# Mixture-of-experts block: routing weights spread once per group of 16 experts and kept in SBUF

## What was changed

The rows of the expert weights are permuted on the host, so that each block of 128 hidden rows holds 8 rows of each of 16 experts; 11 consecutive blocks share one such group of experts. The expanded routing weights are then the same for 11 blocks. TensorE expands four times a chunk instead of 44, ScalarE copies each of the four results from PSUM to an SBUF tile `w_x`, and the multiplication in `hidden` reads `w_x` instead of a PSUM bank. The block loops of ScalarE, VectorE and TensorE are unrolled over the 44 blocks of a chunk; GpSimd's are not. The matrix of ones shrinks from 44 to 4 tiles.

```diff
@@ -41,6 +41,10 @@
 PICKED = -3.0e38
 ROUTED_SCALE = 2.5
 RU = 4
+SE = 16
+SR = 128 // SE
+SB = EI // SR
+NS = NE // SE
 
 
 CHAIN_FIRST, CHAIN_INNER = 4, 27
@@ -82,7 +86,7 @@
         bq_s, bk_s = sb("bq_s", [128, 1], F32), sb("bk_s", [128, 1], F32)
         bv_s, bo_s = sb("bv_s", [128, D], F32), sb("bo_s", [128, 128], F32)
         gb_s = sb("gb_s", [128, NE], F32)
-        onehot_s = sb("onehot_s", [128, RR * 128], F16)
+        onehot_s = sb("onehot_s", [128, NS, 128], F16)
 
         sel_s = sb("sel_s", [128, 4, 4, 128], F16)
         q_sel, k_sel = (sel_s[:, 0], sel_s[:, 1]), (sel_s[:, 2], sel_s[:, 3])
@@ -93,6 +97,7 @@
         x2t_hi = sb("x2t_hi", [128, NC * CT], F16)
         x2t_lo = sb("x2t_lo", [128, NC * CT], F16)
         rwt = sb("rwt", [128, NC * CT], F16)
+        w_x = sb("w_x", [128, NS, CT], F32)
 
 
         x_in, c_in = sb("x_in", [128, CB, D], F32), sb("c_in", [128, CB, D], F32)
@@ -191,7 +196,7 @@
         s_gl, s_es = sem("gate_logits"), sem("gate_exp")
         s_rw, s_rwt, s_rwc = sem("routing_ready"), sem("routing_transposed"), sem("routing_copied")
         s_g, s_u = sem("gate_ready"), sem("up_ready")
-        s_rwe = sem("routing_expanded")
+        s_rwe, s_wx = sem("routing_expanded"), sem("routing_tile_ready")
         s_sg, s_gup = sem("silu_ready"), sem("gate_times_up")
         s_h, s_hh, s_hl = sem("hidden_ready"), sem("hidden_high"), sem("hidden_low")
         s_d = sem("down_done")
@@ -251,7 +256,7 @@
             for dst, src in ((wo_s[:, :], wo), (gw_s[:, :], gate_w)):
                 sp.dma_start(dst, src).then_inc(s_const, 16)
             sp.dma_start(sel_s[:, :, :, :], sel).then_inc(s_sel, 16)
-            sp.dma_start(onehot_s[:, :], onehot).then_inc(s_oh, 16)
+            sp.dma_start(onehot_s[:, :, :], onehot).then_inc(s_oh, 16)
             for k in range(WB):
                 sp.dma_start(w_in[:, k, :], w_all[:, k * PC:(k + 1) * PC]).then_inc(s_w[k], 16)
 
@@ -598,42 +603,45 @@
                 wait(act, s_d, n - 1)
                 a.activation(h_hi[:, k % 2, :], h_f[:, k % 2, :], ACT.Copy).then_inc(s_hh, 1)
 
+            def spread(c, q):
+                wait(act, s_rwe, NS * c + q + 1)
+                wait(act, s_h, (c - 1) * RB + RS + SB * (q + 1))
+                a.activation(w_x[:, q, :], bank(4 + q % 2), ACT.Copy).then_inc(s_wx, 1)
+
             def y_copy(c):
                 wait(act, s_d, RB * (c + 1))
                 wait(act, s_yt, c)
                 a.activation(y_s[:, :], bank(6), ACT.Copy).then_inc(s_yc, 1)
 
-            def turn_of_blocks(first):
-
-                for k in range(RU):
-                    silu(first + k, k)
-                    high(first + (k - 1), k + 1)
-
-
             silu(0, 0)
             silu(1, 1)
             high(0, 0)
-            for k in range(2 * RU):
-                silu(RS + k, k)
-                if k == 4:
+            spread(0, 0)
+            for r in range(RR):
+                silu(RS + r, r)
+                if r == 4:
                     exp_gate(NC - 1, TAIL)
-                high(RS + k - 1, k + 1)
-                if k == 2:
+                high(RS + r - 1, r + 1)
+                if r == 2:
                     copy_x2t(NC - 1, TAIL)
                     high_x2t(NC - 1, tail("x2t") + 1, TAIL)
-            with act.Fori(2, RR // RU) as turn:
-                turn_of_blocks(turn * RU + RS)
+                if r % SB == 3 and r // SB + 1 < NS:
+                    spread(0, r // SB + 1)
             copy_rwt(NC - 1, TAIL)
 
             with act.Fori(1, NC) as c:
                 n = c * RB
                 silu(n, 0)
                 high(n - 1, 1)
+                spread(c, 0)
                 silu(n + 1, 1)
                 high(n, 0)
                 y_copy(c - 1)
-                with act.Fori(0, RR // RU) as turn:
-                    turn_of_blocks(n + turn * RU + RS)
+                for r in range(RR):
+                    silu(n + (RS + r), r)
+                    high(n + (RS + r - 1), r + 1)
+                    if r % SB == 3 and r // SB + 1 < NS:
+                        spread(c, r // SB + 1)
             high(NC * RB - 1, 1)
             y_copy(NC - 1)
 
@@ -865,8 +873,10 @@
                 if routed is None:
                     v.tensor_copy(h_f[:, k % 2, :], gu[:, k % 2, :]).then_inc(s_h, 1)
                 else:
-                    dve.wait_ge(s_rwe, routed + 1)
-                    v.tensor_tensor(h_f[:, k % 2, :], gu[:, k % 2, :], bank(4 + k % 2), ALU.mult).then_inc(s_h, 1)
+                    c, r = routed
+                    if r % SB == 0:
+                        wait(dve, s_wx, NS * c + r // SB + 1)
+                    v.tensor_tensor(h_f[:, k % 2, :], gu[:, k % 2, :], w_x[:, r // SB, :], ALU.mult).then_inc(s_h, 1)
 
             def output(c):
                 wait(dve, s_yt, c + 1)
@@ -874,9 +884,9 @@
                 v.tensor_tensor(o_st[:, :, :].rearrange("p b d -> p (b d)"), x2_chunk(c), bank(7),
                                 ALU.add).then_inc(s_fin, 1)
 
-            def block(c, r, k):
-                gate_up(c * RB + r + (RS + k), k)
-                hidden(c * RB + r + (RS + k), k, c * RR + r + k)
+            def block(c, r):
+                gate_up(c * RB + (RS + r), r)
+                hidden(c * RB + (RS + r), r, (c, r))
 
             def shared_blocks(c):
                 for k in range(RS):
@@ -887,11 +897,10 @@
             shared_blocks(0)
             residual(NC - 1, TAIL)
             x2_moments(NC - 1, tail("wo") + 1, TAIL)
-            block(0, 0, 0)
+            block(0, 0)
             norm_x2(NC - 1)
-            TURNS = 6
-            for r in range(1, TURNS * RU):
-                block(0, r, 0) if r % 2 == 0 else block(0, r - 1, 1)
+            for r in range(1, RR):
+                block(0, r)
                 if r == 6:
                     expert_scores(NC - 1, tail("gate") + 1, TAIL)
                 if r == 9:
@@ -906,15 +915,11 @@
                 if r == 19:
                     sum_weights()
                     weigh_experts()
-            with dve.Fori(TURNS, RR // RU) as turn:
-                for k in range(RU):
-                    block(0, turn * RU, k)
 
             with dve.Fori(1, NC) as c:
                 shared_blocks(c)
-                with dve.Fori(0, RR // RU) as turn:
-                    for k in range(RU):
-                        block(c, turn * RU, k)
+                for r in range(RR):
+                    block(c, r)
                 output(c - 1)
             output(NC - 1)
 
@@ -1177,10 +1182,10 @@
                 split_product(bank(k % 2), bass.ds(block * 128, 128), a, b, True, True).then_inc(s_g, 1)
                 split_product(bank(2 + k % 2), bass.ds(WC + block * 128, 128), a, b, True, True).then_inc(s_u, 1)
 
-            def expand(n, c, k, block):
-
-                wait(pe, s_h, n - 1)
-                t.matmul(bank(4 + k % 2), onehot_s[:, bass.ds(block * 128, 128)], rwt[:, bass.ds(c * CT, CT)],
+            def expand(c, q):
+
+                wait(pe, s_wx, NS * c + q - 1)
+                t.matmul(bank(4 + q % 2), onehot_s[:, q, :], rwt[:, bass.ds(c * CT, CT)],
                          start=True, stop=True).then_inc(s_rwe, 1)
 
             def down(n, k, block, start=False, stop=False):
@@ -1195,35 +1200,26 @@
                     ins = t.transpose(bank(7)[:, b * 128:(b + 1) * 128], y_s[:, b * 128:(b + 1) * 128], ident)
                 ins.then_inc(s_yt, 1)
 
-            def first_turn(c, k):
+            def routed(c, r):
                 n = c * RB
-                gate_and_up(n + RS + k, c, k, k)
-                expand(n + RS + k, c, k, k)
-                if k == 0:
+                gate_and_up(n + (RS + r), c, r, r)
+                if r % SB == 2 and r // SB + 1 < NS:
+                    expand(c, r // SB + 1)
+                if r == 0:
                     wait(pe, s_yc, c)
-                down(n + k, k, RR + k if k < RS else k - RS, start=k == 0)
-
-            def turns(c):
-                n = c * RB
-                with pe.Fori(1, RR // RU) as turn:
-                    r = turn * RU
-                    for k in range(RU):
-                        gate_and_up(n + r + (RS + k), c, k, r + k)
-                        expand(n + r + (RS + k), c, k, r + k)
-                        down(n + r + k, k, r + (k - RS))
-
+                down(n + r, r, RR + r if r < RS else r - RS, start=r == 0)
 
 
             gate_and_up(0, 0, 0, RR)
             gate_and_up(1, 0, 1, RR + 1)
             attention_out(NC - 1, tail("wo"), TAIL)
-            for k in range(RU):
-                first_turn(0, k)
-                if k == 2:
+            expand(0, 0)
+            for r in range(RR):
+                routed(0, r)
+                if r == 2:
                     x2_transpose(NC - 1, tail("x2t"), TAIL)
-                if k == 3:
+                if r == 3:
                     gate(tail("gate"), TAIL)
-            turns(0)
             routing_transpose(NC - 1, tail("rwt"), TAIL)
```

(17 more changed lines are left out.)

## What the kernel has to compute

```python
def _mlp(x, gw, uw, dw):
    return jax.nn.silu(x @ gw.T) * (x @ uw.T) @ dw.T
x = hidden_states.reshape(B * S, H)          # 4096 x 128
rw = _route(x, gate_w, gate_bias)            # 4096 x 64, 8 nonzero in a row
expert_out = jax.vmap(lambda gw_, uw_, dw_: _mlp(x, gw_, uw_, dw_))(Wg, Wu, Wd)
routed = jnp.einsum('eth,te->th', expert_out, rw)
shared = _mlp(x, Sg, Su, Sd)
out = (routed + shared).reshape(B, S, H)
```

## Where the time went without the edit

| | |
|---|---|
| median of 3 runs | 1210.25 us (1203.51 to 1210.58) |
| the profiled execution | 1207.5 us, its span 1205.7 us |
| busy share of the span | PE 93%, VectorE 65%, ScalarE 49%, GpSimd 47% |
| granted clock, 460 us to 1100 us | 1.00 |
| engine shares of the chain that ended last | PE 84%, VectorE 9%, issue 4% |

### Profiler output for the unedited kernel

One profiled execution on the slowest core, in us unless ns is written; L12 is line 12 of the kernel. 1 busy time (PEld: TensorE's weight loads), 2 busy tenths in 40 slices (PEclk: granted clock), 3 DMA queues, 4 the chain that ended last, 5 costly groups with the idle time before them and its releaser, 6 DMA issues.

```text
span 1205.7 us, 28981 instructions
## 1 busy us (share of the span) xinstructions
PE 1123.0 (93%) x8464; PEld 560.4 (46%) x8464; DVE 788.0 (65%) x1520; ACT 591.0 (49%) x1013; POOL 561.6 (47%) x545
## 2 busy tenths in 40 slices
PE   6988888888887899999999999999999999999998
PEld 3555555555564334444444444444444444444443
DVE  3467778677676786666666666666666666666665
ACT  3444544444433545555555555555555555555554
POOL 5144244243310455555555555555555555555554
PEclk8998999898897999999999999999999999999999
DMA  4011221121100000000000000000000000000000
GB/s 162 20 53 40 55 57 41 54 57 26 33 2 1 1 0 0 1 0 0 9 0 0 0 9 0 0 9 0 0 9 0 0 0 9 0 0 9 0 0 17
DMA packets 25705, 20.30 MB, mean 17 GB/s; under 512 B 2000, under 2 KB 25424, under 8 KB 25552
## 3 DMA queue, kind: packets, MB, share of 16 engines
q1 hardware_dynamic: 25680, 19.96, 5.7%
HBM read 17.86 MB, written 2.10 MB: 17 GB/s over the span
## 4 chain that ended last, share of the span: by engine, by line
PE 84%; DVE 9%; issue 4%; ACT 2%; POOL 1%; DVEq 0%; ACTq 0%; POOLq 0%
PE ps L1168 20%; PE ps L1170 19%; PE ps L1169 19%; PE ps L1041 6%; PE ps L1183 6%; PE ps L993 2%; PE ps L1020 2%; PE ps L1027 1%; PE ps L990 1%; DVE score L739 1%; PE ps L958 1%; DVE sum_r L708 1%; PE ps L1005 1%; PE ps L946 1%; PE ps L960 1%
## 5 line engine op out<-in xcount | busy, mean ns | idle before, releaser
L422 POOL TENSOR_TENSOR k_st<-p_s,q_st 128x512 f16<-128x512 f32 x368 | 426.7, 1160 | 403.2 <-ACT q_st L599 386.2
L594 ACT ACTIVATE p_s<-ps 128x512 f32<-128x512 f32 x368 | 219.7, 597 | 381.1 <-PE ps L1170 380.7
L860 DVE TENSOR_TENSOR p_s<-p_s,ps 128x512 f32<-128x512 f32 x368 | 253.0, 688 | 220.7 <-PE ps L1170 150.0
L1168 PE MATMUL ps<-x2t_hi,w_hi 128*128 (+1 forms) x736 | 279.9, 380 | 1.8 <-ACT rwt L528 1.2
L869 DVE TENSOR_TENSOR p_s<-p_s,ps 128x512 f32<-128x512 f32 x352 | 242.2, 688 | 60.1 <-DVE p_s L860 39.7
L1169 PE MATMUL ps<-x2t_lo,w_hi 128*128 (+1 forms) x736 | 279.2, 379 | 0.0
L1170 PE MATMUL ps<-x2t_hi,w_lo 128*128 (+1 forms) x736 | 279.2, 379 | 0.0
L599 ACT ACTIVATE q_st<-p_s 128x512 f16<-128x512 f32 x368 | 228.9, 622 | 11.0 <-DVE p_s L869 9.1
L1168 PE MATMUL ps<-q_st,w_hi 128*128 128x512 f16 x368 | 139.6, 379 | 7.5 <-POOL k_st L422 6.7
L1170 PE MATMUL ps<-q_st,w_lo 128*128 128x512 f16 x368 | 139.5, 379 | 0.0
L1169 PE MATMUL ps<-k_st,w_hi 128*128 128x512 f16 x368 | 139.5, 379 | 0.0
(11 more groups left out here) (128 smaller groups left out, 1087.0 us busy)
## 6 DMA issues: line engine op xcount, KB each, us to landing
w_in<-w_all_dram SPq DMA_DIRECT2D x48, 184.0 KB, 2.4
x_in<-x_dram SPq DMA_DIRECT2D x8, 256.0 KB, 3.3
c_in<-ctx_dram SPq DMA_DIRECT2D x8, 256.0 KB, 3.7
m_in<-mask_dram SPq DMA_DIRECT2D x8, 256.0 KB, 2.8
out_dram<-xn SPq DMA_DIRECT2D x8, 256.0 KB, 2.3
onehot_s<-onehot_dram SPq DMA_DIRECT2D x1, 1408.0 KB, 10.2
sel_s<-sel_dram SPq DMA_DIRECT2D x1, 512.0 KB, 7.2
cst<-consts_dram SPq DMA_DIRECT2D x1, 98.0 KB, 3.3
```

The lines of the kernel that those rows point to most:

```text
L422: g.tensor_tensor(h_lo[:, k % 2, :], h_f[:, k % 2, :], h_hi[:, k % 2, :], ALU.subtract).then_inc(s_hl, 1)
L594: a.activation(sg[:, k % 2, :], bank(k % 2), ACT.Silu).then_inc(s_sg, 1)
L860: v.tensor_tensor(gu[:, k % 2, :], sg[:, k % 2, :], bank(2 + k % 2), ALU.mult).then_inc(s_gup, 1)
L1168: t.matmul(out, w_hi[:, w_at], a, start=start, stop=False)
```

## Measured

The kernel now needs 3.8% more time.

The changed kernel takes 1255.47 us (median of 4 runs, 1251.59 to 1258.08) against 1210.41 us before: ratio 1.0375, 95% interval 1.0316 to 1.0434. It is 45 us slower, with 320 matmuls fewer. The profiled execution has a span of 1256.3 us; before, 1205.7 us.

The account below looks back on a forecast made before the run. VectorE's multiply and GpSimd's subtraction taking turns were to stretch each block from TensorE's 2.16 us to 2.4: 352 x (2.4 - 2.16) = 84 us more than 1210, given as 1292 us, range 1220 to 1375.

Parts of the forecast that it names:

- the two operations cannot run together: Expert phase: VectorE's multiply with two SBUF inputs and GpSimd's subtraction take turns; slower by over 1% was given 0.82.
- TensorE fed would save 69 us: Expert phase: 320 of 352 expansions removed at 0.216 us each save 69 us if TensorE stays fed.
- The price of the conflict: Expert phase: taking turns lengthens a block from 2.16 to 2.4 us (estimate 2.25 to 2.6), 84 us over 352 blocks.
- full series: Multiply, high half and low half one after another with handovers: 0.69 + 0.62 + 1.16 + about 0.3 = 2.8 us a block.
- The slack: Path from products through multiply, high half and low half to down matmul: about 0.2 us spare at 2.16 us a block.
- the strongest way to a faster kernel: Multiply and subtraction phases never meet, only slack limits: about 2.07 us a block, 1178 us; faster by over 1%: 0.12.

## Review

### Why the prediction was right, and where its sums were off

**The main cause.** The change moved one input of VectorE's multiply from PSUM to SBUF, so that both lie in SBUF; such a multiply and GpSimd's subtraction, which also reads SBUF, take turns. The mean multiply went from 688 to 1249 ns and that waiting went into the path that ends at the down product. With the spread tiles left in PSUM, and so without the 32 copies by ScalarE, but all else of the change kept, the kernel took 1160.6 us instead of 1255.5: this conflict costs 95 us, more than the 50 us that the saved matmuls gave (1210.4 to 1160.6). The difference is the measured 45 us. With GpSimd's subtraction replaced by fills that read none of the hidden values (the low halves are then left out of the result), and copies and both SBUF inputs kept, the multiply was back at 692 ns and the kernel at 1152.5 us, so the copies are not the cause. That it is the reading of the subtraction, and not its arithmetic, no run here shows by itself.

**What was foreseen.** The prediction said slower, because the two operations cannot run together. It drew that from a comparison with two SBUF inputs in the routing of the kernel before, 0.91 us next to a GpSimd operation and 0.41 us without it. That held. The Trainium skill, "SBUF — State Buffer", section "Who interferes with whom", says that a VectorE instruction with two SBUF inputs contends with a GpSimd instruction that reads SBUF, not with one that only writes it. Both halves agree with the traces: 1.59 us beside a subtraction, 0.69 us beside a fill.

**TensorE fed would save 69 us.** This was given as the upper bound of the gain (320 matmuls at 0.216 us). Without the conflict 50 us came. In that run a chunk takes 93.7 us against 100.3 before, 6.6 us less where 40 matmuls of 0.216 us would give 8.6; over 8 chunks this is 16 of the 19 us that are missing. TensorE idles 12.0 us in all ahead of the first down matmul of a block, nearly all of it behind the low half; the rest was not traced.

**The price of the conflict, the term that was mis-sized.** The prediction took 2.4 us a block instead of 2.16, 84 us more (the sum with 1210 is 1294, not the 1292 given); the measured total is 45 us more. The steady pattern of the changed kernel repeats every 7.03 us for three blocks, 2.34 us a block; over a whole chunk the six intervals between outputs give 635.0 / 6 = 105.8 us, against 100.3 us before, 5.5 us or 0.125 us for each of 44 routed blocks, half of the 0.24 us assumed. The estimate stood between no waits and full series (2.8 us, each multiply waiting for the low half before it). But one multiply in three comes first and is not held; 230 of 352 are, by 0.85 us in the mean. And not all of the holding lengthens the path. The multiplies took 198 us more than with the tiles in PSUM (439.5 against 241.7 us), while VectorE's idle time ahead of the multiply by up fell by 91 us (from 215.5 to 124.3), and the kernel grew by 95 us: about half fell into time in which VectorE would have waited for TensorE's products anyway.

**The slack, a second step that missed.** The prediction gave, as the strongest way to a faster kernel, 2.07 us a block and 1178 us for phases that do not meet, since the path through the high and low halves had little slack. With the spread tiles in PSUM, where the two operations do not hold each other, the down products come 1.96 to 2.01 us apart and the time is 1160.6 us, 17 us lower: the path leaves more slack than the prediction allowed it. The 2.07 us and the 0.2 us of slack were given without rows that show them. With the tiles in SBUF the phases did not stay apart, although 0.69 + 1.16 = 1.85 us fit into a block. VectorE and GpSimd work on neighbouring blocks; when a multiply is held, everything behind it shifts, and the next one meets the next subtraction.

**The saved matmuls.** With a spare matmul put into each block that has no expansion (328 of them), operand in SBUF, the kernel took 1260.4 us, 5 us more for 71 us of TensorE work. TensorE is 86% busy in the changed kernel (93% before), and its share of the chain that ended last fell from 84% to 39%. The saving was real and lay off the path as soon as the conflict set the pace.

### What to carry to other kernels

Before an operand of VectorE is moved from PSUM to SBUF, look at what GpSimd does in the same stretch: here an element-wise operation with one input in PSUM ran at full speed (0.69 us) beside a GpSimd subtraction, and the same one with both in SBUF took turns with it (up to 1.69 us). Copying a reused tile from PSUM to SBUF can cost more than the reuse saves: the reuse of one spread tile for 11 blocks was worth 4.1% when the multiply read it in PSUM, and cost 3.75% when it read it from an SBUF copy. A recorded duration that doubles for one operation, while a twin of the same size keeps its length, was the mark of the conflict here, since the waiting is booked inside the instruction (1249 ns in the mean) and not as idle time (16.6 us ahead of all 352).

### What the runs showed of the hardware beyond expectation

In the rows of the changed kernel the holding goes both ways, by which comes first: the multiply of 849.39 us kept its 0.69 us, and GpSimd's subtraction, started at 849.56, took 1.55 us; the multiply of 851.21 us, started behind a subtraction, took 1.59 us. And the two engines did not drift into phases that avoid each other, but locked into a pattern of three blocks, two multiplies held and one free, that came back every 7.03 us; 230 of the 352 multiplies were held. The price can't be read from the recorded durations alone: the multiplies were 198 us longer in all than with the tiles in PSUM, the kernel 95 us.
